# Fewer, larger loads for the local weights and the first three float tiles

**Profile.** The page is one execution under the profiler, slowest core; times in us unless marked ns, Lnnn a source line. Parts: engine busy times, 40 slices in busy tenths (PEclk is TensorE's granted clock), DMA queues, the critical chain, the costliest instruction groups (busy, mean ns, idle before and its releaser), DMA issues.

```text
span 104.1 us, 1925 instructions; the slowest of 8 cores (102.9 to 104.1 us)
## 1 busy us (share of the span) xinstructions
PE 98.0 (94%) x702; PEld 82.3 (79%) x702; DVE 73.2 (70%) x160; ACT 53.0 (51%) x114; POOL 6.9 (7%) x17
## 2 busy tenths in 40 slices
PE   5958999999999999999999999999999999999970
PEld 4636999978977977897788797789777788788960
DVE  0399969889979965985796965597587795604441
ACT  5088845484469447654863673736555825320000
POOL 3039900000000000000000000000000000000000
PEclk9999999999999999999999999999999999999997
DMA  2899999999999999999999999994000000000211
GB/s 63 231 261 261 342 288 332 333 312 364 338 322 321 316 296 368 327 333 328 337 332 344 300 340 340 299 294 179 0 0 0 9 0 0 0 0 0 101 50 50
DMA packets 6344, 22.67 MB, mean 218 GB/s; under 512 B 832, under 2 KB 1344, under 8 KB 6336
## 3 DMA queue, kind: packets, MB, share of 16 engines
q1 hardware_dynamic: 6336, 22.57, 66.6%
HBM read 22.04 MB, written 0.52 MB: 217 GB/s over the span
## 4 chain that ended last, share of the span: by engine, by line
PE 88%; DMA 6%; POOL 1%; DVE 1%; SPq 1%; issue 0%; DVEq 0%
PE up L555 26%; PE gate L555 25%; PE turned L645 24%; PE turned L653 7%; DMA lraw<-in_wlocal 6%; PE gate L653 2%; PE gate L560 1%; PE turned L657 1%; SPq L227 1%; POOL lhi L282 1%; POOL llo L285 1%; PE up L560 0%; DVE late L531 0%; DVE xn L545 0%; PE gate L657 0%
## 5 line engine op out<-in xcount | busy, mean ns | idle before, releaser
L349 ACT ACTIVATE hhi<-h 128x256 f16<-128x256 f32 (+1 forms) x24 | 10.0, 418 | 26.5 <-DVE h L492 26.5
L399 DVE TENSOR_TENSOR wlo<-raw,whi 128x512 fp32r<-128x512 f32 x30 | 19.8, 689 | 1.2 <-ACT whi L310 0.6
L310 ACT ACTIVATE whi<-raw 128x512 fp32r<-128x512 f32 x30 | 17.6, 618 | 0.1
L492 DVE SCALAR_TENSOR_TENSOR h<-up,vecs,sg 128x256 f32<-128x256 f32 x14 | 6.7, 482 | 7.0 <-PE up L555 6.7
L506 DVE TENSOR_TENSOR hlo<-h,hhi 128x256 f16<-128x256 f32 (+1 forms) x24 | 10.1, 420 | 1.0 <-ACT hhi L349 1.0
L645 PE MATMUL turned<-wdown,hhi 128*128 128x512 f16 x28 | 10.7, 381 | 0.0
L645 PE MATMUL turned<-wdown,hlo 128*128 128x512 f16 x28 | 10.6, 379 | 0.0
L407 DVE TENSOR_SCALAR wint<-raw 128x1024 f16<-128x1024 int32 x14 | 9.6, 684 | 0.0
L303 ACT ACTIVATE wdown<-raw 128x512 f16<-128x512 int32 x14 | 8.6, 615 | 0.0
L555 PE MATMUL gate<-xhi,wint 128*128 128x256 f16 x56 | 8.4, 273 | 0.0
L555 PE MATMUL up<-xlo,wint 128*128 128x256 f16 x56 | 8.4, 273 | 0.0
(11 more groups left out here) (120 smaller groups left out, 190.7 us busy)
## 6 DMA issues: line engine op xcount, KB each, us to landing
raw<-in_wA SPq DMA_DIRECT2D x14, 768.0 KB, 10.1
raw<-in_wB SPq DMA_DIRECT2D x7, 768.0 KB, 11.1
raw<-in_wB SPq DMA_DIRECT2D x9, 256.0 KB, 7.3
fraw<-in_wfuse SPq DMA_DIRECT2D x3, 512.0 KB, 13.6
xrow<-in_x SPq DMA_DIRECT2D x2, 256.0 KB, 3.3
lraw<-in_wlocal SPq DMA_DIRECT2D x2, 128.0 KB, 5.8
lraw<-in_wlocal SPq DMA_DIRECT2D x1, 256.0 KB, 5.9
fraw<-in_wfuse SPq DMA_DIRECT2D x1, 256.0 KB, 9.2
```

The source lines that it names most:

```text
L310: act.activation(whi[:, b % WB, PARTS[p]], raw[:, u % RAW, PARTS[p]], ACT.Copy).then_inc(s_whi[p], 1)
L349: act.activation(parts_of_h(u)[0][:, u % HB, :], h32[:, u % 2, :], ACT.Copy).then_inc(s_hhi, 1)
L399: dve.tensor_tensor(wlo[:, b % WB, part], raw[:, u % RAW, part], whi[:, b % WB, part].bitcast(F32), ALU.subtract).then_inc(s_wlo[p], 1)
L492: dve.scalar_tensor_tensor(out=h32[:, u % 2, :], in0=banks(u)[1][:, 0:ROWS], scalar=vecs[:, USC + NTH[u]:USC + NTH[u] + 1] if ORDER[u] == ...
```

**Timings so far.**

| what | value |
|---|---|
| median of 3 runs | 107.84 us (106.45, 107.84, 120.06) |
| profiled execution, its time | 105.89 us |
| its span, slowest core (all: 102.9 to 104.1) | 104.1 us |
| PE busy | 98.0 us (94%) x702 |
| DVE, ACT, POOL busy | 73.2, 53.0, 6.9 us |
| DMA packets | 6344, 22.67 MB |
| share of the chain that ended last | PE 88%, DMA 6% |

**Reference program.**

```python
xn = layernorm(x)                                  # 2048 x 512
approx_up = xn @ up_w.T                            # "projection", 128 columns
delta     = xn @ gate_w.T - local_point            # "distance", 128 columns
s = approx_up @ local_approx_output.T
for m in 1..6:                                     # Taylor-like terms
    s += (sign(delta)**m * |delta|**m / m! * approx_up [* (|delta| <= 2.5) if m > 4]) @ fuse_weight[m].T
s += (silu(xn @ ffn_gate_w.T) * (xn @ ffn_up_w.T)) @ ffn_down_w.T        # float, 1248 wide (tiles B)
g = silu((silu(xn @ (gate_t*gate_s).T) * (xn @ (up_t*up_s).T)) @ (down_t*down_s).T)  # ternary, 1792 wide (tiles A)
out = x + s * g
```

**Patch.** The three loads of the local weights (two of 128 KB, one of 256 KB) become one of 512 KB with one semaphore, and GpSimd and ScalarE wait for all of it. In each of the first three float tiles the gate and up parts (256 KB each) become one load of 512 KB; the down part stays its own. There are five issues fewer.

```diff
+LOADS = (slice(0, 2 * CW), DOWN)
-LOCAL_PARTS = DISTANCE_HALVES + (PROJECTION,)
...
         def landed(u, part):
             if u < SPLIT:
-                return s_part[u][part], 16
+                return s_part[u][part // 2], 16
...
-            for n, part in enumerate(LOCAL_PARTS):
-                sp.dma_start(lraw[:, part], wlocal[:, part]).then_inc(s_local[n], 16)
-            def third(u, p):
-                sp.dma_start(target(u)[:, PARTS[p]], source(u)[:, PARTS[p]]).then_inc(s_part[u][p], 16)
-
-            third(0, 0)
-            third(0, 1)
+            sp.dma_start(lraw[:, :], wlocal).then_inc(s_local, 16)
+            def part_of(u, p):
+                sp.dma_start(target(u)[:, LOADS[p]], source(u)[:, LOADS[p]]).then_inc(s_part[u][p], 16)
+
+            part_of(0, 0)
             sp.dma_start(vecs[:, :], vec).then_inc(s_vec, 16)
-            for u in (1, 2):
-                third(u, 0)
-                third(u, 1)
-            third(0, 2)
+            part_of(1, 0)
+            part_of(2, 0)
+            part_of(0, 1)
 
             sp.dma_start(target(SPLIT), source(SPLIT)).then_inc(s_raw[SPLIT % RAW], 16)
-            third(1, 2)
-            third(2, 2)
+            part_of(1, 1)
+            part_of(2, 1)
...
# GpSimd
-            for n, part in enumerate(DISTANCE_HALVES):
-                pool.wait_ge(s_local[n], 16)
+            pool.wait_ge(s_local, 16)
+            for part in DISTANCE_HALVES:
                 pool.tensor_scalar(lhi[:, part], lraw[:, part], 1.0, 1.0, ALU.mult, ALU.mult).then_inc(s_dhi, 1)
...
# ScalarE
-            act.wait_ge(s_local[2], 16)
+            act.wait_ge(s_local, 16)
```

More of the change, by code:

```diff
@@ L147, in build @@
         s_ds = sem("s_ds")
-        s_local = [sem(f"s_local{i}") for i in range(3)]
+        s_local = sem("s_local")
         s_fuse = [sem(f"s_fuse{n}") for n in range(G // 2 + 1)]
-        s_part = [[sem(f"s_part{u}_{p}") for p in range(3)] for u in range(SPLIT)]
+        s_part = [[sem(f"s_part{u}_{p}") for p in range(2)] for u in range(SPLIT)]
         s_raw = [sem(f"s_raw{i}") for i in range(RAW)]
```

**Effect.** Change in run time: +3.0%.

| | before | after |
|---|---|---|
| runs, us | 106.45, 107.84, 120.01, 120.06 | 109.09, 109.44, 109.50, 109.54 |
| median, us | 113.93 | 109.47 |
| profiled execution: time, span, us | 105.89, 104.1 | 109.44, 107.5 |
| spans of the eight cores, us | 102.9 to 104.1 | 103.8 to 107.5 |
| ratio to before, 95% interval | | 1.0297 [1.0273, 1.032] |

The changed kernel is 3% slower. Executions in which a whole die ran at about 0.83 of its clock (some 119 to 120 us with either kernel) are left out of this ratio, of the experiments' ratios and of the times and core counts given for them, so the ratio, and not the two medians, is the result. Against the two other times of before alone, 109.47 us is 2.8% (106.45 us) or 1.5% (107.84 us) more; what the cores of the 107.84 us did is not on record.

The account below looks back on a forecast made before the run. It took TensorE, 94% busy, to bound the kernel from about 10 us, with only the start-up chain within reach; a base of 106.9 us plus 0.5 us for GpSimd's later start gave 107.4 us, range 105.9 to 109.2 us.

Parts of the forecast that it names:

- What bounds the kernel where the change acts: Start-up: waits run from the first local weights piece through GpSimd's distance-half conversions to TensorE; its shift moves the end about equally.
- The landing of the local weights: Start-up: the single 512 KB load lands at 8.05 us, between 7.75 and 8.55; GpSimd could start at 7.5 us before.
- The term of +0.5 us: Start-up: GpSimd waits for all 512 KB, so the chain to TensorE begins 0.5 us later; the forecast's whole sum.
- The conversions behind it stay as they were: GpSimd's conversions after the landing: carried over unchanged in the sum, with nothing added for them.
- TensorE's clock stays full: TensorE around the local products: the sum put nothing for a clock fall, which was left to the slower case.
- the strongest way to slower: Local load lands at 9.2 us (+1.7 us), TensorE idles 2.0 us, clock falls: 110.5 us; slower by over 2%: 0.14.
- The merged gate and up loads cost nothing: First float tile: the gate part coming with the up part adds nothing, being covered by slack before TensorE reads.
- the slack: First float tile: 1.2 us between conversions ending at 10.55 us and TensorE reading at 11.78 us covers the merged load.

**Why the prediction was wrong.**

It forecast 107.4 us, no change that counts, from 105.9 to 109.2 us; measured were 109.47 us, 1.0297 [1.0273, 1.032] times before. The main cause is that GpSimd has to wait for all 512 KB of the local weights: with that wait put into the kernel before and no load touched, the ratio was 1.0304 [1.0221, 1.0387]. With the local weights alone put back in three pieces the loss was gone (1.0026 [0.999, 1.0061]). The wait costs in three ways: a later start, a collision of VectorE and GpSimd, and a fall of TensorE's clock. The sum had only the first.

- **What bounds the kernel where the change acts: right.** It was said that the start counts, through the landing of the local weights, GpSimd's conversions and TensorE. That is still the chain after, and a delay there moves the end one for one: on the slowest core the second float tile began 3.58 us later (18.19 against 14.61 us), and the span grew by 3.4 us.
- **The landing of the local weights: right for the slowest core, and the term about right in size.** It was put at 8.05 us, between 7.75 and 8.55. It was 7.4 to 8.5 us on the eight cores, 8.34 us on the slowest. The term of +0.5 us was 0.87 us on the slowest core (8.42 against 7.55), within what the bounds allowed. It was read on the one core whose first piece had come latest: in the mean of eight cores GpSimd began 1.35 us later and TensorE's local products 0.77 us later. In the span of a core that kept its clock the later start is worth 0.6 us, by the changed kernel with the collision taken away (104.1 us in the mean, against 103.5 in the kernel before on the same chip).
- **The conversions behind it stay as they were: wrong.** The sum carried GpSimd's chain over unchanged. With both halves landing together, VectorE's subtraction for the projection half runs into GpSimd's for the distance half: the pair took 1.92 us instead of 1.44, so TensorE got its operand another 0.5 us later. With VectorE held back until GpSimd was done the pair took 1.42 or 1.43 us on every core, and cores that kept their clock took 104.1 us in the mean, against 104.5 with the collision left in and the idle filled with warm-up matmuls. The Trainium skill, "SBUF — State Buffer", section "Who interferes with whom", says that VectorE and GpSimd share a port pair as an exclusive lock, which a VectorE operation with both inputs in SBUF takes against a GpSimd one that reads SBUF. The trace agrees: VectorE's 0.69 us began at 9.12 us, and the GpSimd operation that began right behind it took 1.23 us and not 0.72.
- **TensorE's clock stays full: this is the step that failed most.** The sum put nothing for it. The prediction named a fall as the strongest way to slower, priced at 110.5 us in all, but only for an idle of 2.0 us and with little weight, because one idle of 1.18 us had passed at full clock. It did not work out the idle that its own landing meant: on the core that it read, TensorE was done with the transposes at 7.68 us and began the local products 0.47 us after GpSimd's conversions, so a landing at 8.55 us, its own upper bound, already meant an idle of about 1.3 us, more than the 1.18 us seen at full clock. In the changed kernel an idle of 1.46 us and one of 0.40 us on the slowest core, and 1.20, 0.19 and 0.39 us on another, were followed by 1.2 GHz for some microseconds; 15 of 32 core spans had a lowered clock, and the slowest of eight cores sets the time. The size of the fall, put at 2 us, was about right: 2.2 us, by two cores with the same start of work (7.74 us against 5.52 us for the same stretch). What was wrong was when it comes and how likely it is. With the idle filled by 12 warm-up matmuls the ratio fell to 1.0102 [1.0062, 1.0141].
- **The merged gate and up loads cost nothing: right in the time.** With the local weights alone put back in three pieces, and these loads left merged, the ratio was 1.0026 [0.999, 1.0061]. That the slack always covers them is not right: on the slowest core of that run the conversions waited for both the first and the second tile's load, and the second tile began 3.77 us after the first, against 2.80 to 3.10 us before.

The slowest core's balance, up to the start of the second float tile: 0.87 us for the landing, 0.49 us for GpSimd's longer way to TensorE (10.45 less 8.42, against 9.09 less 7.55), 2.22 us for the clock, together 3.58 us. With the warm-up matmuls in the idle and VectorE's order changed together, and all loads merged, the ratio was 1.0005 [0.9963, 1.0047]. These two do not take the later start away: the cores that kept their clock still took 0.6 us more than in the kernel before on the same chip (104.4 against 103.8 us), and the ratio hides it because the kernel before itself lost its clock there on 7 of 88 core spans.

What stays open is, first, why some cores keep their clock and others don't. In the changed kernel one core with idles of 1.14, 0.20 and 0.40 us kept it while another with 1.20, 0.19 and 0.39 us did not; with VectorE's order changed, a core with 1.14 and 0.19 us kept it and one with 1.01 and 0.20 us did not. The Trainium skill, "TensorE: Matmul & The Clock Gate", section "What's actually happening", says that the clock is set by how busy TensorE has recently been, and that this is watched in a rhythm that does not start anew with the kernel. By that, nearly equal idles may end either way, which agrees with these cores, but no run here varied the phase. Second, whether the merged gate and up loads make the fall more frequent: with the local weights alone merged, 8 of 32 core spans had a lowered clock and the ratio was 1.0133 [1.001, 1.0257]; with both merged, 15 of 32 and 1.0297.

**What to carry to other kernels.**

Merging loads takes away early starts: when the first consumer needs a part, compare the landing of the first piece with that of the whole, even where the whole lands no later than the last piece did. Where TensorE waits at the end of a start-up phase, price the idle on every core and not on the slowest alone, and don't take a fall of the clock for remote once idles grow past what was seen at full clock; a dozen dummy matmuls in that gap, 1.5 us in all, bought back 2% here. And when two transfers come to land together, look whether the engines that they release then hinder each other.

**What the runs showed of the hardware that was not expected.**

- A load of 512 KB took 0.42 us to issue, as one of 128 KB did (three took 1.38 us), and it was landed 5.8 to 6.9 us after its issue began, where the pieces of 128 KB took 3.2 to 5.8 us and the 256 KB piece 4.7 to 6.1 us.
- Nearly equal idles of TensorE ended in the lower clock (1.2 GHz) on some cores and not on others of the same execution (1.20, 0.19 and 0.39 us against 1.14, 0.20 and 0.40 us). The full clock came back at different times: in the changed kernel it was granted from 13 us on core 4 and from 16 us on core 6, although both had been working without a gap since about 11 us.
- VectorE's and GpSimd's subtractions, each with both inputs in SBUF, lengthen each other both ways: where GpSimd's was first, VectorE's took 1.19 us instead of 0.69.
